# Three gating waves instead of two in a ViT block with a routed FFN: regions per expert, a list of tiles, the third wave gated inside FFN tiles

**Profiler page.** How to read it: one execution, slowest core, us unless ns; L and a number is a source line. 1 busy time by engine, 2 the same in 40 slices (tenths; PEclk the granted TensorE clock), 3 DMA queues, 4 the chain that set the end, 5 groups by cost and what they waited for, 6 DMA issues and landing times.

```text
span 1607.0 us, 48057 instructions
## 1 busy us (share of the span) xinstructions
PE 1399.0 (87%) x14109; PEld 1302.8 (81%) x14110; DVE 1120.1 (70%) x2115; ACT 850.9 (53%) x1583; POOL 758.6 (47%) x888
## 2 busy tenths in 40 slices
PE   5899999999969996537549888888999999999997
PEld 5899999999969996425438877777889899898987
DVE  3687777777775566897747665655677777777775
ACT  4575555555533331637536555555556566565664
POOL 1111222222225541327768888888655555455454
PEclk9999999999989998556769999999999999999999
DMA  8557464464314444002242222222211111111121
GB/s 278 216 204 293 141 228 179 140 228 180 137 42 131 131 129 143 3 13 78 79 148 87 90 88 90 87 90 83 74 59 52 56 56 57 57 52 59 48 64 32
DMA packets 80265, 176.81 MB, mean 110 GB/s; under 512 B 11994, under 2 KB 61080, under 8 KB 79582
## 3 DMA queue, kind: packets, MB, share of 16 engines
q1 hardware_dynamic: 55218, 124.38, 23.5%
q0 software_dynamic: 20224, 40.72, 7.2%
q10 hardware_dynamic: 4780, 11.20, 2.1%
HBM read 130.06 MB, written 47.47 MB: 110 GB/s over the span
## 4 chain that ended last, share of the span: by engine, by line
PE 28%; POOL 11%; issue 10%; DMA 5%; DVE 4%; ACT 1%; POOLq 1%; DVEq 1%; ACTq 0%
PE cps L1106 14%; PE cps L1121 12%; POOL rows L756 7%; DMA out<-H 5%; POOL out L1192 2%; DVE bn L807 2%; POOL H L1183 1%; PE cps L1096 1%; PE cps L1097 1%; DVEq L807 1%; POOL H L1182 0%; DVE hTl L863 0%; ACT H L1010 0%; DVE H L954 0%; POOLq L745 0%
## 5 line engine op out<-in xcount | busy, mean ns | idle before, releaser
L1106 PE MATMUL cps<-H,w1s 128*128 128x256 f16 x3150 | 450.0, 274 | 9.1 <-ACT H L1024 4.7
L1121 PE MATMUL cps<-w2s,H 128*128 x3780 | 418.8, 247 | 41.2 <-DVE H L945 30.6
L1024 ACT ACTIVATE H<-cps,b1s 128x256 f32<-128x256 f32 x630 | 297.9, 473 | 274.0 <-PE cps L1106 246.2
L1121 PEld LDWEIGHTS cps<-w2s,H 128*128 128x128 f16 x3780 | 325.5, 98 | 75.0 <-issue 58.1
L1106 PEld LDWEIGHTS cps<-H,w1s 128*128 x3150 | 300.0, 98 | 40.0 <-issue 14.9
L274 PE MATMUL acc<-wp,xh 128*128 128x192 f16 x1176 | 291.5, 248 | 9.9 <-DVE xl L356 9.8
L276 PE MATMUL acc<-wp,xh 128*128 128x192 f16 x1176 | 291.0, 247 | 0.0
L277 PE MATMUL acc<-wp,xl 128*128 128x192 f16 x1176 | 291.0, 247 | 0.0
L1192 POOL DMA_INDIRECT out<-H x210 | 224.8, 1070 | 140.0 <-issue 139.4
L952 DVE CAST H<-H 128x512 f16<-128x512 f32 x315 | 146.7, 466 | 160.1 <-ACT H L1024 155.2
L424 POOL COPY H<-xr 128x384 f32<-128x384 f32 x168 | 85.5, 509 | 363.6 <-PE tp L261 348.1
(11 more groups left out here) (152 smaller groups left out, 2062.9 us busy)
## 6 DMA issues: line engine op xcount, KB each, us to landing
xr<-x SPq DMA_DIRECT2D x84, 896.0 KB, 4.6
H<-rows SPq DMA_DIRECT2D x105, 196.0 KB
skew<-kpad SPq DMA_DIRECT2D x48, 394.0 KB, 3.4
wsplit<-H ACTq DMA_DIRECT2D x1, 5376.0 KB, 14.9
out<-H POOLq DMA_INDIRECT x210
rows<-H,dest POOLq DMA_INDIRECT x197, 2.4
w1s<-wsplit SPq DMA_DIRECT2D x2, 1536.0 KB, 9.5
H<-w ACTq DMA_DIRECT2D x1, 2304.0 KB, 42.5
```

The lines of the kernel that those rows point to most:

```text
L1024: act.activation(gel[:, b, :], ps[:, bank, 0:TS], ACT.Gelu, bias=b1s[:, bass.ds(NB * ex + b, 1)], scale=1 / WSCALE).then_inc(gel_done, 1)
L1106: mm = pe.matmul(o, w1s[:, h, bass.ds(ex * HID + part * W1F + b * P, P)], mov, start=(n == 0), stop=(n == 4))
L1121: mm = pe.matmul(o, g[:, s, b, t], w2s[:, h, bass.ds(ex * (NB * D) + b * D, D)], start=(b == 0 and j == 0 and n == 0), stop=(b == NB - 1 a ...
```

**Timings so far.**

| what | before |
|---|---|
| time, median of 3 runs (range) | 1610.08 us (1609.28 to 1610.25) |
| the profiled execution: its own time, and its span | 1608.8 us, 1607.0 us |
| TensorE busy | 1399.0 us, 87% |
| VectorE busy | 1120.1 us, 70% |
| ScalarE busy | 850.9 us, 53% |
| GpSimd busy | 758.6 us, 47% |
| TensorE busy from 640 to 740 us, granted clock | 43.9 of 100 us, 0.53 to 0.54 |
| TensorE busy from 1400 to 1560 us, granted clock | 156.6 of 160 us, 1.00 |
| share of the chain that ended last: scatter of rows (L756) | 7% |

**Task.**

```python
h = patches(x) @ W_proj.T + b_proj                  # 128 images, 14*14 patches of 16x16x3, D = 192
h = concatenate([cls_tok, h], axis=1)               # L = 197 tokens per image
h = h + long_conv(layernorm(h))                     # a filter made by a small sine network, per channel
n = layernorm(h)
top = argmax(n @ Wg + bg, axis=-1)                  # 4 experts, one chosen for each token
hid = gelu(n @ W1[e] + b1[e])                       # 192 -> 768, exact GELU
y = hid @ W2[e] + b2[e]                             # 768 -> 192
h = h + y for e == top                              # only the chosen expert counts
```

**Patch.** The waves become 48, 72 and 77 tokens. Every expert has a region of its own in `rows`, which the waves fill one after another, so that only the end of the last wave is padded (7 scatters of pad rows); NT falls from 105 tiles to 102. After each wave a list names the tiles that are complete (20, 56 and 102 in all), with their place and expert. The third wave is gated in units of two tokens inside the tiles 0 to 34, which all engines now run unrolled up to tile 55: statistics in tiles 0 to 7, units in tiles 11 to 31, destinations in tile 32, its scatters from tile 33. VectorE does the residual and the copy of the indices, with four output slots instead of two; layer 1 uses three PSUM banks instead of four. In the gate ScalarE normalises three tokens of four in both waves, constants are made on GpSimd, and a pair of tokens takes nine small products instead of six.

```diff
-WAVES = (74, 123)
-BY_ACT = (3, 2)
-AHEAD = 5
-WAVE_TILES = tuple((n * P + E * (TS - 1)) // TS for n in WAVES)
-NT = sum(WAVE_TILES)
+WAVES = (48, 72, 77)
+CUM = (0, 48, 120, 197)
+BY_ACT = 3
+AHEAD = 4
+NT = (L * P + E * (TS - 1)) // TS
+READY_TILES = tuple((n * P - E * (TS - 1)) // TS for n in CUM[1:3]) + (NT,)
+REGION = (NT + 1) * TS
+PADS = (NT * TS - L * P) // P
+STAT_TILES = 8
+UNIT_TILE = 11
+UNITS = (WAVES[2] + 1) // 2
+HOT_TILE = UNIT_TILE + (UNITS + 1) // 2
+SEND_TILE = HOT_TILE + 2
...
-    for i in range(4):
-        tile(i, i, 0, first=i == 0)
-    with eng.Fori(1, NT // 4 - 1) as it:
+    n1 = READY_TILES[1]
+    for i in range(n1):
+        if i == 0 or wave_of(i) != wave_of(i - 1):
+            eng.wait_ge(ready[wave_of(i)], 1)
+        tile(i, i % 4, i // 4, first=i == 0)
+    eng.wait_ge(ready[2], 1)
+    with eng.Fori(n1 // 4, NT // 4 - 1) as it:
...
             def tile(i, r, it, first=False, last=False):      # VectorE
+                if counted:
+                    low_unit(2 * (i - 1 - UNIT_TILE) + 1)
                 split_h(i, r % 2, 0)
                 if not last:
                     split_x(i + 1, (r + 1) % 2)
+                if counted:
+                    low_unit(2 * (i - UNIT_TILE))
                 split_h(i, r % 2, 2)
+                residual(i, r, it + 1)
                 split_h(i, r % 2, 4)
                 if not first:
-                    output(i - 1, (r + 1) % 2)
+                    output(i - 1, (r - 1) % 4, (r + 1) % 2)
+                if counted:
+                    last_wave(i)
...
+            def last_wave(i):
+                if i < STAT_TILES:
+                    n = WAVES[2]
+                    stats(2, n * i // STAT_TILES, n * (i + 1) // STAT_TILES)
+                if i == STAT_TILES:
+                    variance(2)
+                if i == STAT_TILES + 1:
+                    scales(2)
+                if i == STAT_TILES + 2:
+                    tile_list(1)
+                if i == HOT_TILE:
+                    dve.wait_ge(u_logit, UNITS)
+                    choose(2)
+                if i == HOT_TILE + 1:
+                    destinations(2)
+                if i == HOT_TILE + 3:
+                    tile_list(2)
...
-            def layer1(i, b, r, s, ex):                        # TensorE
-                bank = (2 * r + b) % 4
-                wait(pe, gel_done, NB * i + b - 3)
-                o = ps[:, bank, 0:TS]
+            def layer1(i, b, s, ex):
+                wait(pe, gel_done, NB * i + b - 2)
+                o = ps[:, b % 3, 0:TS]
...
+                    if isinstance(i, int) and b in (2, 5):
+                        p = 2 * (i - UNIT_TILE) + (b == 5)
+                        turn_unit(p)           # three transposes
+                        logit_unit(p - 1)      # nine products of 8 columns
+                        if i == HOT_TILE + 1 and b == 2:
+                            counts(2)
...
+            for i in range(READY_TILES[1]):                    # GpSimd
+                if i:
+                    store(i - 1, (i - 1) % 4)
+                k = READY_TILES[0] - 4
+                send(pool, 1, *(share(SEND_FIRST, WAVES[1], i + j, k) for j in range(2)))
+                if i == SEND_TILE:
+                    pool.wait_ge(dest_done[2], 1)
+                k = READY_TILES[1] - 4 - SEND_TILE
+                send(pool, 2, *(share(0, WAVES[2] + PADS, i - SEND_TILE + j, k) for j in range(2)))
+            with pool.Fori(READY_TILES[1] // 4, NT // 4) as it:
+                for r in range(4):
+                    store(4 * it + r - 1, (r - 1) % 4)
```

More of the change, by code:

```diff
@@ L63 @@
 SEND_FIRST = 8
-assert sum(WAVES) == L and WAVE_TILES[0] % 4 == 0 and TG % 2 == 0 and E * max(WAVES) <= 512
+STAT_TILES = 8
[3 more added lines that the diff above has]
+SEND_TILE = HOT_TILE + 2
+assert sum(WAVES) == L and all(n % 4 == 0 for n in READY_TILES[:2]) and (NT * TS - L * P) % P == 0
 def vit_block(nc, x, cls_tok, wprojT, b_proj, zT, trow, fw1T, fw2T, fw3T, fcols, f3cols,
@@ L71, in vit_block @@
     wsplit = nc.dram_tensor("wsplit", (P, 2 * WF), F16).ap()
-    rows = nc.dram_tensor("rows", (NT * TS, ROW), F32).ap()
+    rows = nc.dram_tensor("rows", (E * REGION, ROW), F32).ap()
     out_rows = out.rearrange("b t c -> (b t) c")
@@ L595, in _, with wave_of, tile_loop @@
                     turn(g + 2, s % 2)
[L598 to L618, removed]
-    for i in range(4):
-        tile(i, i, 0, first=i == 0)
-    with eng.Fori(1, NT // 4 - 1) as it:
+GROUPS = tuple(n // TG for n in WAVES[:2])
+def wave_of(i):
+    return sum(i >= n for n in READY_TILES[:2]) if isinstance(i, int) else 2
+def tile_loop(eng, tile, ready):
+    n1 = READY_TILES[1]
[5 more added lines that the diff above has]
+    with eng.Fori(n1 // 4, NT // 4 - 1) as it:
         for r in range(4):
@@ L655, in stage_c @@
         dest = [sb(st, f"dest{w}", [P, n], I32) for w, n in enumerate(WAVES)]
-        paddest = [sb(st, f"paddest{w}", [P, 8], I32) for w in range(2)]
+        paddest = sb(st, "paddest", [P, 8], I32)
         padrow = sb(st, "padrow", [P, ROW])
[L658 to L663, removed]
+        experts = [sb(st, f"experts{w}", [1, n], I32) for w, n in enumerate(READY_TILES)]
+        places = [sb(st, f"places{w}", [1, n], I32) for w, n in enumerate(READY_TILES)]
@@ new lines, in stage_c @@
+        NW = max(WAVES)
+        wg = sb(st, "wg", [P, PB, 2, 2 * E], F16)
+        bg2 = sb(st, "bg2", [P, 2 * E])
+        triu = sb(st, "triu", [P, P], F16)
+        ones16 = sb(st, "ones16", [P, P], F16)
+        ones = sb(st, "ones", [P, NW])
+        padno = sb(st, "padno", [P, 8])
+        padpos = sb(st, "padpos", [P, 8])
+        padt = sb(st, "padt", [P, 8])
+        tileno = sb(st, "tileno", [1, NT])
+        tilep = sb(st, "tilep", [1, NT])
+        tilee = sb(st, "tilee", [1, NT])
@@ new lines, in stage_c @@
+        tilet = sb(st, "tilet", [1, NT])
+        v2 = sb(st, "v2", [P, NW])
+        t2 = sb(st, "t2", [P, NW])
+        mx = sb(st, "mx", [P, NW])
+        oh = [sb(st, f"oh{w}", [P, E, n], F16) for w, n in enumerate(WAVES)]
+        NE = (NW + NW % 2) * E
+        shared = sb(st, "shared", [P, 2 * NE])
+        pos = shared[:, 0:E * NW].rearrange("p (e t) -> p e t", e=E)
+        lg = shared[:, NE:2 * NE].rearrange("p (t e) -> p t e", e=E)
+        bn_last = shared[:, 0:6 * WAVES[2]].rearrange("p (t s) -> p t s", s=6)
@@ L666, in stage_c @@
+        (tot, count, tiles, tiles_before, fresh, upto, first_at, shift, jump, region, region_tiles, base, gap, gaps, pad_at,
+         pad_jump) = (sb(st, name, [P, E]) for name in (
+             "tot", "count", "tiles", "tiles_before", "fresh", "upto", "first_at", "shift", "jump", "region",
+             "region_tiles", "base", "gap", "gaps", "pad_at", "pad_jump"))
+        gs = ExitStack()
         wg_raw = sb(gs, "wg_raw", [P, PB, 2 * E])
-        wg = sb(gs, "wg", [P, PB, 2, 2 * E], F16)
-        bg2 = sb(gs, "bg2", [P, 2 * E])
@@ L685, in stage_c, with take @@
         hTl = sb(gs, "hTl", [P, 2, TG // 2 * PB * P], F16)
[L686 to L692, removed]
+        gs.close()
         w2s = sb(st, "w2s", [P, 2, W2F], F16)
         at = [0]
-        def take(shape, dt=F32, parts=P):
+        def take(shape, dt=F32, end=WAVES[0] * ROW):
             n = math.prod(shape) * (1 if dt != F16 else 2) // (1 if dt != F16 else 4)
-            v = Hflat[0:parts, at[0]:at[0] + n]
+            v = Hflat[:, at[0]:at[0] + n]
             at[0] += n
-            assert at[0] <= WAVES[0] * ROW
+            assert at[0] <= end
             if dt != F32:
@@ L714, in stage_c @@
         gl = take([2, NB, TS], F16)
-        z = take([2, 2, ROW])
-        zi = [take([2]).bitcast(I32) for s in range(2)]
+        z = take([4, 2, ROW])
+        zi = take([4, 2]).bitcast(I32)
+        at[0] = CUM[1] * ROW
+        unit_end = (CUM[1] + SEND_FIRST) * ROW
+        un = take([2, 2 * D], end=unit_end)
+        uTh = take([2, PB * P], F16, end=unit_end)
+        uTl = take([2, PB * P], F16, end=unit_end)
         ps = st.enter_context(nc.psum_tensor("cps", [P, 8, 512], F32))
-        cc, w1_in, w2_in, sorted0, sorted1 = (sem(s) for s in ("c_consts", "w1_in", "w2_in", "sorted0", "sorted1"))
+        cc, w1_in, w2_in = (sem(s) for s in ("c_consts", "w1_in", "w2_in"))
+        sent_rows = [sem(f"sent_rows{w}") for w in range(3)]
+        sent_first = sem("sent_first")
         g_bn, g_sqrt, g_norm, g_norm_pool, g_norm_dve, g_scaled, g_turn, g_high, g_low, g_logit, g_step, wg_high, wg_low = (
@@ L724, in stage_c @@
                              "g_step", "wg_high", "wg_low"))
-        ready = [sem(f"dest_ready{w}") for w in range(2)]
+        u_norm, u_turn, u_high, u_low, u_logit = (sem(s) for s in ("u_norm", "u_turn", "u_high", "u_low", "u_logit"))
+        dest_done = [sem(f"dest_done{w}") for w in range(3)]
+        ready = [sem(f"dest_ready{w}") for w in range(3)]
+        g_consts, pad_ready = sem("g_consts"), sem("pad_ready")
```

(248 more changed lines are left out.)

274 lines of the change are left out of this document (106 added, 168 removed).

**Forecast.** The first wave's gating and scatters bound the FFN start; GpSimd, then nearly full TensorE, bound the tiles. 1610 - 68 - 21 - 40 + 34 + 11 + 25 + 10 = 1561 us; predicted 1560 us, range 1528 to 1600 us.

**Outcome.** Run time went down by 3.0%.

| | before | after |
|---|---|---|
| time, median (range) | 1610.16 us (1609.28 to 1611.04) | 1563.05 us (1559.17 to 1563.46) |
| ratio, 95% interval | | 0.9699 [0.9682, 0.9715] |
| the profiled execution: time, span | 1608.8 us, 1607.0 us | 1562.86 us, 1561.0 us |
| layer 1 of the first tile begins | 827.05 us | 758.38 us |
| first output add on VectorE | 842.0 us | 774.6 us |

A forecast was written before the change was run, and what follows sets the result against it.

The forecast's parts named there:

- The start 68 us earlier: Before the first FFN tile: 26 statistics, seven gate groups and 32 scatters fewer put the first tile at about 757, 68 us earlier.
- Three tiles fewer, 21 us: In the FFN tiles: three tiles fewer save 21 us.
- GpSimd's slowdown gone, 40 us: In the FFN tiles: residual on VectorE with four output slots takes away most of the GpSimd slowdown, about 40 us.
- Statistics of the last wave in eight tiles, 11 us: On VectorE: 77 statistics in eight tiles, 2.5 us each tile, of which about 11 us does not fit.
- Units on TensorE, 34 us: Inside the tiles: 39 units of twelve short matmuls, estimated at 0.9 us each, cost TensorE 34 us.
- Serial steps on VectorE, 25 us: Choosing, placing, moments and two lists, about 32 us, stand before the hidden layer's split; some 25 us reach TensorE.
- GpSimd at the last wave, 10 us: The last wave's 84 scatters make GpSimd's tiles longer than TensorE's, costing about 10 us.
- The way to a slower time that the prediction named: VectorE paces all 56 early tiles at about 9.4 us, not 8.3; about 1622 us; chance of over 0.2% slower 0.10.

**Why the prediction was right, and which terms were not.**

The main cause of the 47 us is the earlier start of the FFN: layer 1 of the first tile begins at 758.4 us instead of 827.1 us, because only 48 tokens of every image, not 74, have to be gated and scattered one after another before it. With the first wave alone set to 72 tokens (the second to 48) the start came at 806.6 us, and the time was 1608.64 us, that of the kernel before. After the start the change about breaks even: what it saves on tiles and on GpSimd's residual, it pays back by gating the last wave inside the tiles, and 15 us more; the end of the program takes 6 us more.

- **The start 68 us earlier** (statistics, groups and 32 scatters fewer): measured 68.7 us: 9 us before the first gate group, 17 us in the groups, 5 us in choosing and placing and 40 us in the scatters, less 3 us between the last scatter and layer 1. Right, mechanism and size. (The forecast put the first tile at 757 us, which would have been 70 us earlier; its own 68 us give 759 us.)
- **Three tiles fewer, 21 us, and GpSimd's slowdown gone, 40 us.** The slowdown is that of the tiles that ran while GpSimd scattered rows and did the residual. Before, the first 37 tiles took 8.01 us each and the later ones 6.94 us, so it was 37 x 1.07 = 40 us. After, no output add waits for GpSimd's residual. With the residual alone put back on GpSimd, and the four output slots kept, the time is 26.5 us longer. The mechanism is right; that the 40 us were gained in full is not shown. Other things hold many of these tiles by now, and the slots alone were not tried.
- **Statistics of the last wave in eight tiles, 11 us.** These tiles took 66.3 us where eight of 6.94 us are 55.5 us: 10.8 us. Right.
- **Units on TensorE, 34 us** (a unit is the gate of two tokens: three transposes and nine small products; 39 of them at the estimated 0.9 us would be 35 us). That TensorE would be the limit was right: it is 98% busy in these tiles. The price was not: a unit takes from 867.58 to 868.14 us, 0.56 us where 0.9 us was estimated, since nine products with 8 columns follow each other every 0.025 us. The 19 tiles with most of the units took 146.9 us where 19 of 6.94 us are 131.9 us: 15 us.
- **Serial steps on VectorE, 25 us** (moments, choosing, placing and the two lists of tiles, which hold up the split of the hidden layer). Measured 11.6 us in tiles 8 to 11 and 22.3 us in tiles 30 to 35, together 34 us. Too small: a list alone holds VectorE for 7.4 us, and behind the stop of 5.83 us TensorE ran 6 us at a granted clock of 0.50, which the forecast had not counted. With both lists cut into four parts the time fell by 9.5 us to 1553.57 us.
- **GpSimd at the last wave, 10 us.** Measured 23.6 us in tiles 44 to 55. Half of it was named: the 84 scatters and the output scatters between them keep GpSimd busy from 1048 to 1221 us, output slots run out, and eight tiles take 67.1 us where 8 x 6.94 us are 55.5, so 11.6 us for the 10 that were forecast. The other half was not: the first tile of the last list cannot be loaded before the last scatter, and one step of 18.6 us costs 11.7 us more than a tile. With a last wave of 69 tokens spread over more tiles (76 scatters in 25 tiles, not 84 in 19) these tiles ran at TensorE's pace, 6.68 us, and the time was 1531.29 us.
- **Not forecast:** the tiles outside these stretches run a little faster than the 6.94 us of before, 6.71 us in tiles 35 to 44 and 6.85 us in tiles 55 to 99, which are a loop of four tiles, some 6 us in all; and the span ends 14.4 us after the last output add, against 8.4 us before. These 6 us are one instruction of GpSimd, a DRAIN behind the last scatter, which takes 8.40 us instead of 2.36 us. With the last wave at 69 tokens it took 7.75 us, in the other edits of the change 8.40 us or a little over; what sets its length is not shown.

So what comes back inside the tiles was 80 us by forecast (34 + 11 + 25 + 10), and 11 + 15 + 34 + 24 - 6 = 78 us by the trace. The forecast of 1560 us against 1563 us owes something to luck: 19 us too much for the units stand against 23 us too little for the serial steps and for GpSimd. What carried it was the start, which is a chain of single steps whose spacing the trace before showed.

The way to a slower time that the prediction named, VectorE holding all early tiles at 9.4 us, did not come: only where VectorE had statistics or serial steps did it hold the pace, at 8.3 us and over; beside the units it waited 21.8 of 138 us for ScalarE, and TensorE was the limit.

**What to carry to other kernels.**

A chain of single steps in front of a throughput stage (here gate, places and scatters at 1.28 us each) is worth its full length: of 48.2 us put back at the start, 45.6 us came out at the end. Work moved from it into the stage cost here what it took on the engine that was full there, 15 us for the units on TensorE. Work that goes into the gaps of a pipelined loop should go in pieces shorter than the slack of one step: one piece of 7.4 us stopped TensorE and left it at the lower clock, four pieces of 1.2 to 3 us mostly fitted. And add up issue-bound work for each stretch on the engine that issues it: at 1.3 us a scatter, 6.7 us a tile had room for three scatters of rows beside two of output, and not for 4.4. Ask as well what has to wait for the last of them: one load behind the last scatter cost as much as all the slower tiles before it.

**What the runs showed of the hardware that was not expected.**

A scatter of 128 rows costs GpSimd 0.98 us and 0.30 us to the next: the 48 of the first wave start 1.29 us apart with the FFN not yet begun, and 114 scatters from 1070 to 1221 us, beside the FFN, 1.33 us apart. This made issue, not data, the limit: the DMA share was 0.28 from 1150 to 1244 us, and with the last wave of 69 tokens it was 0.34 with TensorE busy all of the time.

Tiles that are written out one by one take 6.68 us where nothing holds them; in the loop of four tiles every fourth takes 7.5 us. TensorE's weight loads wait there, in the timeline after:

```profile
1284.51 0.49 PEld L1271 LDWEIGHTS cps<-w2s,H 128*128 128x128 f16 x6 [0.69 <-issue]
```

The page after has 64 packets on one instruction queue (19 before), with 56 tiles now written out, and those tiles are not slower for it. The Trainium skill, "Runtime: NRT & Kernel Launch", section "Instruction fetch mechanics", says that straight code is fetched ahead and that a taken branch out of what is held stops the engine for a fetch. The trace agrees with the first; for the second, the DMA queues show no instruction packet from 1300 to 1500 us, where the loop pays its 0.69 us, so whatever is waited for at its turn is not a fetch that the profile records.
